# A recommendation tower on one core: one-hot pieces of 1024 columns in a ring of five, and the last cycle by tiles

### What does this kernel compute?

```python
e = jnp.stack([tbl_0[ids[:, 0]], ..., tbl_26[ids[:, 26]]], axis=1)   # 2048 x 27 x 128
interactions = jnp.einsum('bnd,bmd->bnm', e, e)
i, j = jnp.triu_indices(27, k=1)
z = interactions[:, i, j]                                            # 2048 x 351
h = jnp.concatenate([z, dense_ctx], axis=1)                          # 2048 x 367
h = jnp.maximum(h @ W_top1 + b_top1, 0.0)                            # 512
h = jnp.maximum(h @ W_top2 + b_top2, 0.0)                            # 256
y = h @ W_top3
```

### What does the change do?

One-hot columns are made and read in pieces of 1024 instead of 2048, and the ring holds five such pieces instead of three of the larger. A lookup counts its pieces by `parts`. In the last cycle tile 0's Gram products, and all three layers of the former pair, go ahead of the turn of tile 1; tile 0 and tile 1 then have stores, loads of z and layers of their own, on 128 columns. Each tile's products go through a DRAM tensor of their own, in runs of 32 values for 64, and each of the four quarters is stored in two DMAs (rows 0 to 15, 16 to 26).

```diff
-ONEHOT_RING = 3
+PIECE = 1024
+ONEHOT_RING = 5
...
-        onehot = sb("onehot", [P, ONEHOT_RING, ROWS_PER * PAIR], F32R)
+        onehot = sb("onehot", [P, ONEHOT_RING, PIECE], F32R)
+        last_products = nc.dram_tensor("last_products", (TILES, NF, NF, QUARTERS, GROUPS), F32)
+        ROW_PARTS = ((0, 16), (16, NF))
...
+            def store_tile(t):
+                sp.wait_ge(gram_taken, LAST * PAIR_GRAMS + (t + 1) * TILE_GRAMS)
+                for q in range(QUARTERS):
+                    half, s = divmod(q, ABREAST)
+                    row = half * HALF_ROWS + s * NF
+                    for f0, f1 in ROW_PARTS:
+                        sp.dma_start(last_products[t, f0:f1, :, q, :],
+                                     gram[row + f0:row + f1, s, :, t * GROUPS:(t + 1) * GROUPS]
+                                     ).then_inc(last_products_out[t], 16)
+            def load_tile_z(t):
+                sp.wait_ge(mlp_full, (LAST - 1) * MLP_CHUNKS + M1)
+                sp.wait_ge(last_products_out[t], QUARTERS * len(ROW_PARTS) * 16)
+                c0 = t * P
+                for step in range(STEPS - 1):
+                    n = STEP_FIRSTS[step] * SHIFTS
+                    sp.dma_start(z[0:n, step, c0:c0 + P], tile_entries(t, step, 1, SHIFTS + 1)
+                                 ).then_inc(last_z_loaded[t], 16)
...
-            for p in range(PAIRS - 2, PAIRS):
-                store_y(p)
+            store_tile(0)
+            load_tile_z(0)
+            store_y(LAST - 1)
+            store_tile(1)
+            load_tile_z(1)
+            store_y(LAST)
...
             def look_up(i):
-                chunks = ROWS_PER // pairs
+                chunks = ROWS_PER // parts
                 width = pairs * PAIR
-                for part in range(pairs):
+                for part in range(parts):
...
-                if p == PAIRS - 1:
-                    turn(p, 1)
+                if p == LAST:
                     gram_products(p, 0)
-                    gram_products(p, 1)
                 if p > 0:
...
-                    layer1(p - 1)
+                    layer1(p - 1, chunk, 0, PAIR)
-                if p < PAIRS - 1:
+                if p < LAST:
                     turn(p, 1)
                 if p > 0:
-                    layer2(p - 1)
+                    layer2(chunk, 0, PAIR)
-                if p < PAIRS - 1:
+                if p < LAST:
                     gram_products(p, 0)
                 if p > 0:
-                    layer3(p - 1)
-                if p < PAIRS - 1:
-                    gram_products(p, 1)
+                    layer3(chunk, 0, PAIR)
+                if p == LAST:
+                    turn(p, 1)
+                gram_products(p, 1)
+            for t in range(TILES):
+                chunk = (LAST + t) * MLP_CHUNKS
+                pe.wait_ge(last_z_loaded[t], Z_LOADS * 16)
+                layer1(LAST, chunk, t * P, (t + 1) * P)
+                layer2(chunk, t * P, (t + 1) * P)
+                layer3(chunk, t * P, (t + 1) * P)
```

### Where does the old version spend its time?

How to read it: one execution, slowest core, us unless ns; L and a number is a source line. 1 busy time by engine, 2 the same in 40 slices (tenths; PEclk the granted TensorE clock), 3 DMA queues, 4 the chain that set the end, 5 groups by cost and what they waited for, 6 DMA issues and landing times.

```text
span 380.0 us, 8137 instructions
## 1 busy us (share of the span) xinstructions
PE 336.2 (88%) x3492; PEld 283.5 (75%) x3492; DVE 190.4 (50%) x102; ACT 185.4 (49%) x325; POOL 257.8 (68%) x279
## 2 busy tenths in 40 slices
PE   3877799979999999999999999999999999528966
PEld 2766788669788788878887888787887888418854
DVE  4898838797109660787049532982098504000000
ACT  4677572243563365544554366435634657314422
POOL 6777777777777777777777777777777777770000
PEclk9999999989999999999999999999999999956999
DMA  7989725448126841575244923582165325320310
GB/s 168 235 213 281 183 52 136 130 106 172 50 61 149 156 110 53 133 155 129 58 109 126 184 54 82 150 176 68 52 151 123 75 58 129 97 55 11 79 41 0
DMA packets 44498, 43.23 MB, mean 114 GB/s; under 512 B 30426, under 2 KB 34764, under 8 KB 44462
## 3 DMA queue, kind: packets, MB, share of 16 engines
q1 hardware_dynamic: 35758, 24.86, 30.1%
q0 software_dynamic: 8704, 17.84, 17.6%
HBM read 36.70 MB, written 5.98 MB: 112 GB/s over the span
## 4 chain that ended last, share of the span: by engine, by line
PE 54%; POOL 15%; issue 9%; ACT 8%; DMA 6%; DVE 5%; SPq 1%; POOLq 0%; DVEq 0%
POOL rows L385 15%; PE emb_ps L411 13%; PE emb_ps L413 12%; PE gram_ps L440 11%; PE mlp_ps L459 10%; PE mlp_ps L469 6%; DVE onehot L547 4%; ACT emb L617 4%; DMA h<-tbl_rows 3%; PE emb_ps L423 2%; DVE table_lo L563 2%; DMA ids_b<-ids_onehot 2%; PE mlp_ps L478 2%; DMA gram<-tbl_rows 1%; ACT emb L597 1%
## 5 line engine op out<-in xcount | busy, mean ns | idle before, releaser
L385 POOL DMA_INDIRECT rows<-tbl_rows,idx x272 | 257.0, 945 | 83.8 <-issue 81.4
L547 DVE TENSOR_TENSOR onehot<-ids_b,row_id 125x2048 fp32r<-125x2048 int32 x70 | 155.8, 2283 | 121.3 <-PE emb_ps L413 108.7
L411 PE MATMUL emb_ps<-onehot,table_hi 125*128 125x512 f32 (+1 forms) x400 | 138.1, 359 | 12.9 <-DVE table_lo L563 7.9
L413 PE MATMUL emb_ps<-onehot,table_lo 125*128 125x512 f32 (+1 forms) x400 | 135.2, 352 | 0.0
L411 PEld LDWEIGHTS emb_ps<-onehot,table_hi 125*128 125x128 f32 x400 | 77.9, 195 | 27.9 <-issue 7.1
L413 PEld LDWEIGHTS emb_ps<-onehot,table_lo 125*128 125x128 f32 x400 | 78.1, 195 | 9.0
L440 PEld LDWEIGHTS gram_ps<-emb 128*54 128x54 f32 x2048 | 55.3, 133 | 5.1 <-issue 4.8
L423 PE MATMUL emb_ps<-ident,rows 128*128 128x128 f32 x272 | 40.2, 288 | 21.0 <-DMA rows<-tbl_rows,idx 12.2
L440 PE MATMUL gram_ps<-emb 128*54 128x54 f32 x2048 | 57.3, 217 | 0.0
L423 PEld LDWEIGHTS emb_ps<-ident,rows 128*128 128x128 f32 x272 | 31.4, 144 | 30.2 <-issue 15.3
L617 ACT COPY emb<-emb_ps 128x512 f32<-128x512 f32 (+1 forms) x80 | 42.6, 640 | 14.4 <-PE emb_ps L423 14.2
(11 more groups left out here) (21 smaller groups left out, 70.0 us busy)
## 6 DMA issues: line engine op xcount, KB each, us to landing
products<-gram SPq DMA_DIRECT2D x32, 182.2 KB
ids_b<-ids_onehot SPq DMA_DIRECT2D x6, 768.0 KB, 7.7
rows<-tbl_rows,idx POOLq DMA_INDIRECT x272, 3.1
gram<-tbl_rows SPq DMA_DIRECT2D x8, 480.0 KB
ids_b<-ids_onehot SPq DMA_DIRECT2D x6, 512.0 KB, 6.2
z<-products SPq DMA_DIRECT2D x16, 126.0 KB
h<-tbl_rows SPq DMA_DIRECT2D x2, 480.0 KB
w_sb<-w SPq DMA_DIRECT2D x1, 768.0 KB
```

Source lines behind the costliest of these rows:

```text
L385: pool.indirect_dma_start(out=rows[:, t, f, :], out_offset=None, in_=gathered_tables[f], in_offset=bass.IndirectOffsetOnAxis(ap=idx[:, p, ...
L411: nc.tensor.matmul(ps[:, 0:width], table_hi[0:ROWS, k, j, :], columns[:, c, :], start=j == 0, stop=False)
L413: last = nc.tensor.matmul(ps[:, 0:width], table_lo[0:ROWS, k, j, :], columns[:, c, :], start=False, stop=j == ROWS_PER - 1)
L547: nc.vector.tensor_tensor(onehot[0:ROWS, seq % ONEHOT_RING, :].rearrange("p (j b) -> p j b", b=width), *operands, ALU.is_equal).then_inc(o ...
```

### What were the times without the change?

| stretch (us) | PE busy | DVE busy | ACT busy | POOL busy | granted clock | GB/s |
|---|---|---|---|---|---|---|
| 0 to 20 | 12.75 | 10.72 | 12.95 | 14.08 | 1.00 | 202 |
| 20 to 310 | 274.00 | 172.86 | 147.13 | 219.18 | 0.99 | 121 |
| 310 to 330 | 17.09 | 4.58 | 12.38 | 15.09 | 1.00 | 111 |
| 330 to 344 | 3.26 | 0.00 | 1.48 | 9.44 | 0.54 | 52 |
| 344 to 380 | 29.14 | 0.00 | 12.58 | 0.00 | 0.94 | 33 |

### Faster or slower?

The edit saved 1.6% of the run time.

The changed kernel takes 375.37 us (median of ten, 374.19 to 377.1), the kernel before 381.05 us in the same comparison; the ratio is 0.9838, with a 95% interval of 0.9806 to 0.9869. That lies inside the forecast's range, 1.6 us under the 377 us named, and within 2% as thought likeliest. The profiled execution took 376.17 us with a span of 374.4 us, 5.6 us less than before.

The account below looks back on a forecast made before the run. GpSimd's unbroken gathers were taken as the bound to 341.4 us, so only the tail could move: z 1 us earlier, layers 4.3 us shorter, 2 us given back, summed as about 3.5 us off, near 377 us (range 372.5 to 380.5).

Parts of the forecast that it names:

- The gathers as the bound: GpSimd's 272 gathers run without pause from 2.8 to 341.4 us; the ring cannot bring the last one forward.
- The ring as mere upkeep: One-hot ring: smaller pieces only have to keep TensorE from falling behind; no gain was credited to them.
- The hole: TensorE's wait in the last turn, 328.65 to 344.45 us: 15.5 us of work just fits into 15.8.
- Eight stores for four: Last stores: issuing eight takes 6.5 us, four took 4.35; costs 2 us of the gain from earlier stores.
- its 2.5: Tile 1's stores, behind its shorter Gram products: they start near 351, 2.5 us earlier.
- 1 + 4.3 - 2: Tail's sum: z 1 us earlier, layers 4.3 us shorter, 2 us given back after TensorE's idling.
- the 3.5 forecast: Whole kernel: about 3.5 us off, ending near 377 us.
- Half the columns, at half the clock: Last layers: 7 us for 11.3 on half the columns, with 2 us given back after TensorE idles some 8 us.
- The 2 us: Last layers: loss after TensorE's idling, taken from four transposes that took 1.09 us for 0.63 after such idling.
- The rival: Smaller pieces cost VectorE more, lookups lag, gathers wait each cycle: 386 us; slower by over 2% had chance 0.04.

Follow-up runs that it names:

- the ring alone: Pieces of 1024 and a ring of five put into the kernel before, its last cycle left as it was: 380.71 us, ratio 0.9996.
- the order alone: Changed kernel, but with the last pair's stores, loads of z and layers on both tiles at once behind the new order: 381.01 us, ratio 1.0001.

### Why the prediction held, and where a step was off

**The main cause.** The kernel gained 5.7 us, from 381.05 to 375.37 us, because the last cycle's work stands differently behind the gathers: tile 0's Gram products and the former pair's layers fill TensorE's wait for the last gathers, so that the last stores start 3.6 us earlier (349.89 for 353.48), and only one tile's layers are left behind the last DMA trip, 9.1 us for 11.3 from first layer to last copy. The last cycle without the new ring kept 2.8 us of the gain on one occasion (378.38 us beside 381.22 for the kernel before) and 4.5 us on another (377.02 beside 381.53, with the full change at 375.87). The ring without the last cycle took 380.71 us, and the new order with the last pair's layers kept whole 381.01 us, both as before. The split without the order was not run.

**The gathers as the bound.** The prediction said that GpSimd gathers without pause and that the ring can't bring the last gather forward. It held: the last gather starts at 341.5 us for 341.4, and with the ring alone at 341.2 us.

**The ring as mere upkeep.** The prediction gave the ring no share and took TensorE's arrival in the last cycle as fixed. That step failed. In the old order an arrival at tile 0's turn at 328.65 instead of 320.07 us left the stores at 353.5; in the new order the stores follow the start of that turn by 29.4 us wherever TensorE doesn't wait for gathers there (324.71 to 354.10 with the old ring, 328.94 to 358.35 with a delay put in, 322.49 to 351.91 in a second profile of the full change). A delay of 6.1 us put into the changed kernel cost 7.0 us in the medians (382.37 for 375.37), and 5.9 us between two executions whose second cycle began nearly alike; in the kernel before it cost nothing (381.13 us). So what brings TensorE earlier can pay now. The times say that the ring does so: the full change was 1.2 us quicker than the last cycle with the old ring on the same chip, where all six executions with the old ring took 376.9 us or more and five of six with the new one 376.37 us or less, and 3.0 us quicker on different occasions. The way in which it does is not shown: with the new ring TensorE's early waits for VectorE were 6.1 us instead of 11.4, yet in the two profiles from one chip it reached tile 0's turn together (322.49 and 322.36 us). How large the share is and how it comes about stay open, as TensorE's arrival spreads by itself: with the same ring the second cycle's layers began between 90.1 and 95.1 us.

**The hole.** The prediction put 15.5 us of work, tile 0's Gram products and the former pair's layers, into a hole of 15.8 us that began at 328.65 us, with tile 1's Gram products near 347 us and the stores near 351. The mechanism held. The work took 14.7 us (327.85 to 342.54): the Gram products took 3.4 us for the 4.2 forecast. The 4.2 was half of 8.44 us, which had run behind a long wait at a granted clock of 0.78; a cycle earlier the kernel before took 3.49 us for one tile. TensorE had also come 0.8 us earlier in this execution (327.85 for 328.65). Tile 1's Gram products began at 345.86 (3.44 us, for 3.5 forecast), the stores at 349.89: 3.6 us earlier for 2.5 forecast.

**Eight stores for four.** The prediction charged 2 us for them and had z arrive 1 us earlier, though 2 off its 2.5 leaves 0.5; nor do its 1 + 4.3 - 2 make 3.5, but 3.3. This is the term that was mis-sized most: after the first store z came only 0.4 us later than before. With the stores 3.6 us earlier that makes z 3.2 us earlier in all (363.30 for 366.48), 2.2 us more than was written, and by 2.2 us the gain exceeds the 3.5 forecast. Issuing took 7.14 us, one of the eight 1.97 us, and 6.0 to 7.2 us in the other profiles of the new last cycle, for 6.5 forecast. The chain of the changed kernel shows what stands between the stores' issue and the loads of z, and behind the loads:

```profile
356.20 2.44 DMA last_products<-gram
...
361.24 2.02 DMA z<-last_products
```

From first store to first load it took 8.82 us; before it was 7.80 us, since four stores were issued in 4.35 us and 3.45 us passed until the loads began:

```profile
361.28 1.68 SPq L322 DMA_DIRECT2D z<-products  x2
```

From the loads' first issue to the layer it took 4.59 us for 5.20. So most of the longer issue took the place of waiting (1.68 us behind the last issue for 3.45); that the loads were quicker because half the data was loaded is likely, but no run separates it. The Trainium skill, "DMA: Bandwidth & Descriptors", section on the anatomy of one DMA, gives a fixed cost of about 2.0 us for a DMA issued by GpSimd, most of it the wait until the last byte is confirmed; the 2.44 and 2.02 us from the start of the last issue, for DMAs issued by SyncE, are near that.

**Half the columns, at half the clock.** The prediction took 4.3 us off the layers and gave 2 us back to TensorE's clock; the trace has 2.25 us off in all between the same two starts, for 2.3 forecast. The mechanism held, and the close sum is partly luck, as both terms were half a microsecond too small: behind work, tile 0's layers took 6.59 us (349.23 to 355.82), 4.75 us off 11.34, and tile 1's took 9.09, 2.50 us more. The 2 us had been read from transposes behind 3.86 us without work. Tile 0's first layer took 3.00 us; tile 1's, behind 7.51 us without work, 5.49 us at a granted clock of 0.52 from 363 to 369 us, near the level of 1.2 GHz. With 26 matmuls in that gap the clock was 1.00 (2.4 GHz), the layer took 3.00 us, and the kernel 374.22 us for 375.87. The windows (TensorE, its weight loads, VectorE, ScalarE, GpSimd busy; granted clock; DMA share; GB/s), first of the changed kernel, then with the 26 matmuls, where the stretch also holds the start of the second layer:

```profile
363.00:369.00 6.00, 5.49 (x24) 5.20 (x24) 0.00 (x0) 1.28 (x4) 0.00 (x0) 0.52 0.00 0
```

```profile
363.00:369.00 6.00, 5.08 (x42) 4.67 (x40) 0.00 (x0) 1.84 (x5) 0.00 (x0) 1.00 0.00 1
```

The Trainium skill, "TensorE: Matmul & The Clock Gate", Part 1, says that a gate passes all or half of the clock's pulses by how busy the engine has been; the two durations and the two clocks agree with that.

**The rival.** The strongest way to slower was that smaller pieces cost VectorE so much that lookups lag, to 386 us. They do cost VectorE more, 160.2 us for 155.8 on the same columns, but TensorE's waits for VectorE's one-hot columns and tables in the first 110 us fell, from 10.3 us in the kernel before to 4.5 in the changed one, so that way wasn't taken.

### What carries over to other kernels?

Work that fills an engine's wait for the bounding stream can turn that engine into the next bound, as it did TensorE here: afterwards, look at when it arrives, since a delay upstream that the wait used to hide can now reach the end. Before crediting a finer ring or a longer DMA issue with a time, ask whether it lies inside a wait. If the last step sits behind a DMA trip, cutting it in two pays for the half that is done meanwhile, less what the idling before the other half costs in clock.

### What was not expected of the hardware?

Twenty-six matmuls whose result nobody reads, put between the last tile's stores and its layers, are worth 1.65 us in a kernel of 375.87 us. And TensorE's place in the second cycle differed by 5 us (90.1 to 95.1) between profiled executions of kernels that are the same up to there. What is lost or won by then is kept: in every profile, of either kernel or ring, the seventh cycle's layers begin 202.6 us after the second's (202.55 to 202.66). The granted clock dipped in some executions in the first 40 us, as the windows of the run with the order alone show beside those of the full change:

```profile
20.00:30.00 10.00, 8.37 (x54) 7.39 (x54) 10.00 (x13) 8.40 (x14) 7.56 (x9) 0.88 0.80 202
30.00:40.00 10.00, 7.39 (x44) 6.37 (x43) 7.40 (x9) 6.18 (x10) 7.56 (x9) 0.83 0.98 290
```

```profile
20.00:30.00 10.00, 7.25 (x52) 6.53 (x52) 10.00 (x12) 8.04 (x13) 7.56 (x9) 1.00 0.88 213
30.00:40.00 10.00, 7.31 (x53) 6.23 (x53) 7.47 (x10) 7.50 (x13) 7.56 (x9) 1.00 1.04 282
```

The first had a granted clock of 0.88 and 0.83 there and began its second cycle's layers at 93.9 us, the other had 1.00 and began at 90.1 us. That dip isn't the whole difference: an execution with the ring alone had the same 0.88 and 0.83 and began them at 92.1 us, with a clock of 1.00 from 80 to 90 us where the run with the order alone had 0.83. What sets these dips stays open.
